# A graph attention kernel: TensorE transposes the next probabilities ahead of its second filler product

**Profiler page.** How to read it: one execution, slowest core, us unless ns; L and a number is a source line. 1 busy time by engine, 2 the same in 40 slices (tenths; PEclk the granted TensorE clock), 3 DMA queues, 4 the chain that set the end, 5 groups by cost and what they waited for, 6 DMA issues and landing times.

```text
span 512.1 us, 10360 instructions
## 1 busy us (share of the span) xinstructions
PE 474.5 (93%) x3358; PEld 436.9 (85%) x3358; DVE 466.3 (91%) x1229; ACT 415.9 (81%) x835; POOL 383.7 (75%) x520
## 2 busy tenths in 40 slices
PE   5857889999999999999999999999999999899983
PEld 3756778989998899989998899989998899889963
DVE  5899998999998999999998999999999999998746
ACT  4978887798789978898789978898789978996753
POOL 3553867986789767996789777997789767866643
PEclk9968899999999999999999999999999999999998
DMA  8773222111132111311132112321132011300112
GB/s 281 280 241 70 85 83 84 22 42 22 63 103 84 43 43 63 119 47 23 63 104 83 43 42 64 104 61 22 64 104 83 1 43 63 104 1 2 42 42 82
DMA packets 25050, 38.61 MB, mean 75 GB/s; under 512 B 9378, under 2 KB 9506, under 8 KB 24995
## 3 DMA queue, kind: packets, MB, share of 16 engines
q1 hardware_dynamic: 24994, 37.92, 23.4%
HBM read 29.49 MB, written 8.42 MB: 74 GB/s over the span
## 4 chain that ended last, share of the span: by engine, by line
PE 56%; DVE 20%; POOL 10%; ACT 6%; issue 5%; DMA 2%; SPq 0%; POOLq 0%; ACTq 0%; DVEq 0%
PE bank_att L1108 23%; PE bank_acc L1152 13%; PE bank_mix L1108 9%; PE bank_pt L1145 7%; DVE pt_lo L890 3%; DVE score L869 2%; PE bank_pt L1108 2%; DVE score L878 2%; POOL xs_lo L392 2%; ACT pt_hi L631 2%; POOL elu L457 2%; DVE x L844 2%; DMA xT_sb<-xT_d 1%; POOL o_per_row L469 1%; POOL o_per_row L472 1%
## 5 line engine op out<-in xcount | busy, mean ns | idle before, releaser
L1108 PE MATMUL bank_att<-h_hi,pt_hi 128*128 128x256 f32 x512 | 147.8, 289 | 9.3 <-DVE pt_lo L890 5.7
L1108 PE MATMUL bank_att<-h_lo,pt_hi 128*128 128x256 f32 x512 | 146.0, 285 | 0.0
L1108 PE MATMUL bank_att<-h_hi,pt_lo 128*128 128x256 f32 x512 | 145.9, 285 | 0.0
L1108 PEld LDWEIGHTS bank_att<-h_hi,pt_hi 128*128 128x128 f32 x512 | 98.5, 192 | 19.7 <-DVE elu L899 8.4
L1108 PEld LDWEIGHTS bank_att<-h_lo,pt_hi 128*128 128x128 f32 x512 | 98.4, 192 | 1.8
L1108 PEld LDWEIGHTS bank_att<-h_hi,pt_lo 128*128 128x128 f32 x512 | 98.5, 192 | 0.0
L890 DVE TENSOR_TENSOR pt_lo<-bank_pt,pt_hi 128x512 fp32r<-128x512 f32 x128 | 82.4, 682 | 3.3 <-ACT pt_hi L631 0.8
L869 DVE SCALAR_TENSOR_TENSOR score<-score 128x1024 f32<-128x1024 f32 x64 | 83.5, 1305 | 1.7 <-ACT score L617 1.5
L461 POOL TENSOR_TENSOR x1s_lo<-elu,x1s_hi 128x256 fp32r<-128x256 f32 x61 | 64.4, 1055 | 23.5 <-ACT x1s_hi L679 19.2
L1145 PE MATMUL bank_pt<-ident,score 128*128 128x128 f32 x512 | 68.7, 276 | 11.2 <-DVE score L856 10.6
L693 ACT ACTIVATE elu<-bank_att,per_row 128x256 f32<-128x256 f32 x63 | 29.9, 474 | 60.3 <-PE bank_att L1108 42.5
(11 more groups left out here) (174 smaller groups left out, 1121.6 us busy)
## 6 DMA issues: line engine op xcount, KB each, us to landing
x<-x_d SPq DMA_DIRECT2D x32, 256.0 KB, 2.8
out_d<-x SPq DMA_DIRECT2D x32, 256.0 KB, 2.0
xT_sb<-xT_d SPq DMA_DIRECT2D x26, 256.0 KB, 2.7
adj_sb<-adj_d SPq DMA_DIRECT2D x8, 512.0 KB, 5.8
adj_sb<-adjT_d SPq DMA_DIRECT2D x7, 512.0 KB, 7.5
s2b<-s_rows_d SPq DMA_DIRECT2D x7, 512.0 KB, 4.3
x<-xT_d SPq DMA_DIRECT2D x6, 256.0 KB, 4.1
x<-adjT_d SPq DMA_DIRECT2D x1, 512.0 KB, 10.4
```

The costliest lines, as they stand in the source:

```text
L1108: mm = pe.matmul(bank, lhs[l](p), rhs[r](p), start=first and j == 0, stop=last and j == len(passes) - 1, skip_group_check=skip)
```

**Old kernel.**

| what | us |
|---|---|
| median of three runs | 512.15 |
| the profiled execution's own time | 513.9 |
| its span in the profile | 512.1 |
| TensorE matmuls busy | 474.5 (93%) |
| VectorE busy | 466.3 (91%) |
| ScalarE busy | 415.9 (81%) |
| GpSimd busy | 383.7 (75%) |
| TensorE's share of the chain that ended last | 56% |
| VectorE's, GpSimd's, ScalarE's share of it | 20%, 10%, 6% |
| TensorE idle before the transpositions (L1145), to VectorE's L856 | 10.6, 7 times |
| ScalarE's first ELU pass (L693) | 0.474 each |

**Computes.**

```python
# x (8, 1024, 256), adj (1024, 1024) of 0/1, all float32
h = x @ W0                                            # B N F
s1, s2 = h @ a1, h @ a2
e = leaky_relu(s1[:, :, None] + s2[:, None, :], 0.2) * adj
att = softmax(e, axis=2)
x = layernorm(x + elu(att @ h + beta * h))            # first layer
deg = adj.sum(axis=1)
norm_adj = adj * deg**-0.5[:, None] * deg**-0.5[None, :]
x = layernorm(x + norm_adj @ (x @ W1) + bias)         # second layer
```

**Modification.** Two statements of TensorE's step change places. No instruction is added or taken out, and no other engine's order changes.

```diff
                 filler(b, u, t, 0)
                 if live(b, t):
                     attend(n, u, 1).then_inc(att_done, 1)
+                if live(b, t, 1):
+                    transpose_prob(b, t)
                 filler(b, u, t, 1)
-                if live(b, t, 1):
-                    transpose_prob(b, t)
```

More of the change, by code:

```diff
@@ L1240, in step @@
                     attend(n, u, 1).then_inc(att_done, 1)
-                filler(b, u, t, 1)
                 if live(b, t, 1):
                     transpose_prob(b, t)
+                filler(b, u, t, 1)
                 if n == 7:
```

**Forecast.** The chain of waits was taken to run over VectorE and GpSimd in a batch's first two steps, then TensorE. The sum 512.15 + 3.5 - 1.0 gave about 514.6 us; predicted was 514.4 us, 511.0 to 517.5.

**Effect.** Change in run time: +1.4%.

The changed kernel takes 520.56 us (median of four runs, 518.89 to 521.62), the kernel before 512.29 us in the runs beside it. The ratio is 1.0143, with a 95% interval of 1.0120 to 1.0166: 1.4% slower (the two medians alone give 1.6%, inside the interval). The profiled execution took 521.44 us, with a span of 519.6 us.

The account below looks back on a forecast made before the run.

Parts of the forecast that it names:

- the first place of the loss: Steps making h for the next batch: the second four transpositions wait for h_lo, the filler ends later; 0.5 to 0.7 us per batch.
- 3 to 4 us of loss: Total loss claimed over the six batches that make h for the next, at 0.5 to 0.7 us each.
- The adjacency products of step 2 then start 0.4 us later.: TensorE, behind the delayed filler: adjacency products start at 226.7, not 226.26, 0.4 us later.
- ScalarE's order adds 0.1 to 0.3 us per batch.: ScalarE takes the odd h before the second pt_hi; the filler's later end pushes pt_hi: 0.1 to 0.3 us more per batch.
- The forecast's way to the other side: Slack before the next attention product absorbs TensorE's delay, pt comes 0.15 to 0.3 us earlier: near 510.5 us; faster, chance 0.2.
- The gain: Last step of a batch: pt_hi starts near 254.1 instead of 254.24, 0.15 us, seven times, 1 us.

**Why the prediction was wrong.**

**The direction and the first place of the loss were right.** The forecast was 514.4 us (511.0 to 517.5), slower than before, since the second four transpositions wait until VectorE has taken h_lo (the rest of the first filler's tile of h) out of their bank, and the second filler, which had covered that wait, now stands behind it. VectorE takes h_lo only behind gt_lo, the 1.29 us rest of the last batch's adjacency products. The filler behind this wait, in steps 2 and 3 of six batches, is the main cause of the measured 1.4% (520.56 us against 512.29). In the changed kernel the transpositions wait 8.3 us for h_lo, in steps 2 and 3 of six batches; before, the list of waits has none. With the new order in those twelve steps alone the kernel took 520.69 us against 513.36, with it everywhere else 512.02. With the new order kept and h_lo taken ahead of gt_lo the time was 0.9993 (0.9978 to 1.0007) of the kernel before and no such wait was left; h_lo taken first in the old order gave 1.0002 (0.9979 to 1.0026). The Trainium skill says in "TensorE: Matmul & The Clock Gate", section "Step-by-step: what each phase is for", that matmuls stay in program order and only weight loads are pulled ahead. The trace agrees: the filler, whose operands were ready, started behind the 0.75 us wait.

**The size was not.** Forecast were 3 to 4 us of loss, six batches at 0.5 to 0.7 us. The changed kernel loses 1.32 us per batch by the start of step 4, which makes 7.9 in six. Two terms of the forecast's sum failed.

- *The adjacency products of step 2 then start 0.4 us later.* They start 0.81 us later in the timeline and 0.74 us in the chain of waits, in whose times the forecast counted. The second four transpositions had already been held by h_lo before the change: in the batch read here h_lo ended at 225.48, and in the chain before they follow 0.16 us later.

```profile
225.53 0.11 issue
225.64 0.63 PE bank_pt L1145 x4
```

  In the changed kernel h_lo ends at 227.91, and they follow 0.15 us later:

```profile
228.06 0.63 PE bank_pt L1145 x4
228.69 0.73 PE bank_mix L1108 x6
```

  Counted from the same point of the batch, their release did not move, so all six products of the filler, 0.73 us, went in behind them. The forecast had let them start at 225.5 and end near 226.0, and the filler end at 226.7. But they start at 225.64 and take 0.63 us, and the filler behind them would have ended at 227.0.
- *ScalarE's order adds 0.1 to 0.3 us per batch.* It cost 0.7. ScalarE takes the odd tile of h ahead of the second pt_hi, so that pt_hi came 0.99 us later in step 2. The next scores came as late behind it, and VectorE's pass over them (L869) started 0.27 us later and took 1.63 us in place of 1.33; its L856 behind that took 0.47 in place of 0.35. So h_lo of step 3 was 0.69 us later, more than half of it by these longer operations, and the same wait struck again. With ScalarE taking the second pt_hi first the kernel took 515.77 us against 513.36, a batch took 58.19 us in place of 58.85, and the wait for h_lo was left in one step per batch. The forecast had worked out step 2 only and taken step 3 for free, which it is only when h_lo comes in time there.

**What the forecast said of slack was half true.** The forecast's way to the other side was that TensorE's delay is absorbed ahead of the next attention product. Of the 0.81 us in step 2, 0.39 are left at step 3's ELU pass: the attention products of step 3 had stood 0.10 us behind the adjacency products before the change and then taken 1.66 us in the chain for their first half, where steps 4 to 6 show 1.42. That all of it is absorbed did not come: behind step 3, where the adjacency products are 1.38 us late, the ELU pass of step 4 is still 1.32 us late.

**The gain was about right.** A gain of 0.15 us was forecast once per batch, where the chain of waits leaves TensorE and ScalarE can round the transposed probabilities right behind its two ELU passes; 0.24 us was measured in the changed kernel. The forecast called this the last step of the batch, with TensorE on the chain up to it. It is the last but one, step 6: in step 7 the chain runs over VectorE and GpSimd, and its attention products, from 256.35 us on, are not on it. With the new order outside steps 2 and 3 alone the kernel ran at 0.9979 (0.9963 to 0.9995) of the time before, 1.1 us less, where 1 us was forecast.

Six batches at 1.32 us less seven times 0.24 us in step 6 make 6.2 us; the spans differ by 7.5 and the medians by 8.3. Of the rest 0.5 us lies in two batches, where VectorE's cast of xT in step 1 waits 0.73 and 1.00 us for its load (before, 0.19 and 0.36), and h_lo of step 2 comes 0.22 and 0.32 us later. What remains was not traced to a place.

That VectorE's pass took longer in step 3 was seen, not tested by an experiment. In the changed kernel GpSimd's product (0.60 us) had started 0.06 us ahead of it; before, the pass started 0.21 us ahead of GpSimd's product, which then took 1.59 us. In step 4 of the kernel before the product ran for 0.24 us of the pass, which took 1.32 us; in step 4 of the changed kernel it had ended, and the pass took 1.22. The Trainium skill says in "SBUF — State Buffer", section "SBUF: two separate sides", that a VectorE operation with two SBUF inputs and a GpSimd operation that reads SBUF lock a shared port pair: whichever starts first has it for its whole instruction, and the other is blocked. The traces agree in who is held up; in size they do not quite: against the 1.22 us the pass grew by 0.41, where the product ran for 0.54 us of it.

**What to carry to other kernels.**

On an engine that works in order, what stands behind a wait waits too: put the work that is ready ahead of the work that may wait, and before moving something earlier, look up every wait it has, not only the one on its main operand. Bank reuse was the wait that ended last here. When a release does not move, the delay is the whole length of what was put behind it, here 0.73 us of filler. Follow it then through the other engines' fixed orders into the next step; here that was half of the loss. If the move is wanted all the same, first move up what frees the bank.

**What the runs showed of the hardware that had not been expected.**

Splitting the eight transpositions around a filler can make them longer. In the W1 steps of the changed kernel a block of eight takes 0.87 us in the chain of waits. With four ahead of the filler and four behind it, they took 0.66 and 0.45 us in step 6 of a batch, 1.11 together, and the point at which the chain goes on to the next batch came 0.22 us later behind the ELU pass than in the kernel before. In step 5 they took 0.47 and 0.44 us, so that the split as such cost little there. In step 6 the first four started right behind VectorE's L856, for which their weight loads had waited 0.23 us; why they then took 0.66 us was not tried.
